# An expert loop in blocks of 256 rows in place of 384

### Which function is being tuned?

```python
x = x + tanh(g_xattn[0]) * xattn(layernorm(x), ctx, ctx, ...)
x = x + tanh(g_ffn[0]) * ffn(layernorm(x), router_w, router_b, up, down)

def ffn(x, router_w, router_b, expert_up, expert_down):
    probs = softmax(x_flat @ router_w + router_b)
    top_w, top_idx = top_k(probs, 2)
    comb = sum(top_w[..., None] * one_hot(top_idx, 8), axis=1)
    for e in range(8):
        h = gelu(x_flat @ expert_up[e].T)          # 128 -> 512
        output += comb[:, e:e + 1] * (h @ expert_down[e].T)
```

### Which lines change?

A block has 256 rows in two parts. Block buffer, transposed copy, hidden rows, padding, row buffers and index columns shrink with it, and there are two output banks. The number of turns is computed by division by two in place of three. Nothing else changes.

```diff
-PARTS = 3
-TRIO = PARTS * P
-THIRD_OF_512 = 171.0
-ROOM = ROWS + TRIO
-MOST_TURNS = (ROWS + TRIO - 1) // TRIO
+PARTS = 2
+PAIR = PARTS * P
+HALF_OF_512 = 256.0
+ROOM = ROWS + PAIR
+MOST_TURNS = (ROWS + PAIR - 1) // PAIR
...
-        hidden = rows_sb[:, 0:FC * TRIO].rearrange("p (c r) -> p c r", c=FC)
+        hidden = rows_sb[:, 0:FC * PAIR].rearrange("p (c r) -> p c r", c=FC)
...
-        blkT = sb("blkT", [P, 2, TRIO], F32R)
+        blkT = sb("blkT", [P, 2, PAIR], F32R)
...
-        down_bank = [bank[4], bank[5], bank[7]]
+        down_bank = [bank[4], bank[5]]
...
-                    load_block(i * TRIO + e * ROOM)
+                    load_block(i * PAIR + e * ROOM)
...
-                        nc.scalar.activation(hidden[:, c], bank[c][:, 0:TRIO], ACT.Gelu).then_inc(gelu_ok, 1)
+                        nc.scalar.activation(hidden[:, c], bank[c][:, 0:PAIR], ACT.Gelu).then_inc(gelu_ok, 1)
...
-            chain.step(nc.vector.tensor_scalar(turns_i[:], parts_i[:], float(PARTS - 1), THIRD_OF_512, ALU.add, ALU.mult))
+            chain.step(nc.vector.tensor_scalar(turns_i[:], parts_i[:], float(PARTS - 1), HALF_OF_512, ALU.add, ALU.mult))
...
-                nc.vector.tensor_copy(blkT[:, LEAD], bank[6][:, 0:TRIO]).then_inc(blk_lead, 1)
+                nc.vector.tensor_copy(blkT[:, LEAD], bank[6][:, 0:PAIR]).then_inc(blk_lead, 1)
                 dve.wait_ge(blk_lead, g + 1)
-                nc.vector.tensor_tensor(blkT[:, REST], bank[6][:, 0:TRIO], blkT[:, LEAD].bitcast(F32), ALU.subtract).then_inc(blkT_ok, 1)
+                nc.vector.tensor_tensor(blkT[:, REST], bank[6][:, 0:PAIR], blkT[:, LEAD].bitcast(F32), ALU.subtract).then_inc(blkT_ok, 1)
...
-                            m = mm(bank[c][:, 0:TRIO], up_parts[e % AHEAD][:, w_part, c * P:(c + 1) * P], blkT[:, r_part],
+                            m = mm(bank[c][:, 0:PAIR], up_parts[e % AHEAD][:, w_part, c * P:(c + 1) * P], blkT[:, r_part],
```

More of the change, by code:

```diff
@@ L275, in pad_expert @@
                 at = sp.value_load(end_at[0:1, e:e + 1], min_val=e * ROOM, max_val=e * ROOM + ROWS)
-                sp.dma_start(rec[bass.ds(at, TRIO), :].rearrange("(h p) c -> p h c", p=P), pad_rec[:]).then_inc(pads_in[e], 16)
+                sp.dma_start(rec[bass.ds(at, PAIR), :].rearrange("(h p) c -> p h c", p=P), pad_rec[:]).then_inc(pads_in[e], 16)
             for e in range(PADDED_AHEAD):
@@ L281, in load_block @@
             def load_block(at):
-                sp.dma_start(blk[:], rec[bass.ds(at, TRIO), :].rearrange("(h p) c -> p h c", p=P)).then_inc(blk_in, 16)
+                sp.dma_start(blk[:], rec[bass.ds(at, PAIR), :].rearrange("(h p) c -> p h c", p=P)).then_inc(blk_in, 16)
             done = 0
@@ L1176 @@
     rec = nc.dram_tensor("records", (NE * ROOM, REC), F32).ap()
-    halves = nc.dram_tensor("halves", (2 * (ROWS + TRIO), P), F32).ap()
+    halves = nc.dram_tensor("halves", (2 * (ROWS + PAIR), P), F32).ap()
     flamingo_block(nc, *args, rec, halves, y)
```

### What did one profiled run look like?

One profiled execution on the slowest core, in us unless ns is written; L12 is line 12 of the kernel. 1 busy time (PEld: TensorE's weight loads), 2 busy tenths in 40 slices (PEclk: granted clock), 3 DMA queues, 4 the chain that ended last, 5 costly groups with the idle time before them and its releaser, 6 DMA issues.

```text
span 487.3 us, 14089 instructions
## 1 busy us (share of the span) xinstructions
PE 425.7 (87%) x4502; PEld 329.2 (68%) x4502; DVE 328.1 (67%) x1127; ACT 308.5 (63%) x890; POOL 259.5 (53%) x313
## 2 busy tenths in 40 slices
PE   2988799999999999999999996907999999999900
PEld 2554466666666676766667664806999999999900
DVE  3798365878888798887988895822556564454553
ACT  1687888989898898988989894611433433434300
POOL 5456743442467385673856817670565555555520
PEclk9999899999999999999999998655999999999975
DMA  4429300000000000000100001122333334232559
GB/s 125 130 87 275 115 1 3 2 2 3 1 25 23 6 30 13 17 29 0 35 12 17 30 3 54 41 88 64 91 90 109 90 83 120 72 93 73 148 175 287
DMA packets 43137, 32.42 MB, mean 67 GB/s; under 512 B 4464, under 2 KB 38768, under 8 KB 43104
## 3 DMA queue, kind: packets, MB, share of 16 engines
q1 hardware_dynamic: 38528, 22.30, 16.8%
q0 software_dynamic: 4576, 9.71, 5.7%
HBM read 18.50 MB, written 13.50 MB: 66 GB/s over the span
## 4 chain that ended last, share of the span: by engine, by line
PE 78%; DVE 6%; DMA 5%; ACT 3%; issue 3%; POOL 2%; SPq 1%; POOLq 0%; DVEq 0%; ACTq 0%
PE bank L1026 14%; PE bank L1014 13%; PE bank L1153 13%; PE bank L1004 11%; PE bank L1144 11%; PE bank L1000 6%; PE bank L1129 2%; PE bank L1041 2%; DMA halves<-probs,ids 2%; PE bank L1034 2%; POOL records L398 1%; DMA KT<-halves 1%; DVE rows_sb L627 1%; PE bank L1043 1%; PE bank L961 1%
## 5 line engine op out<-in xcount | busy, mean ns | idle before, releaser
L518 ACT ACTIVATE probs<-bank,nmax 128x128 f32<-128x128 f32 x512 | 143.8, 396 | 23.0 <-DVE nmax L665 23.0
L462 POOL DMA_INDIRECT halves<-probs,ids x75 | 72.6, 967 | 68.0 <-DVE probs L924 51.9
L665 DVE TENSOR_REDUCE nmax<-bank 128x4 f32<-128x512 f32 x128 | 83.0, 687 | 37.8 <-PE bank L1004 34.9
L599 ACT ACTIVATE rows_sb<-bank 128x384 f32<-128x384 f32 x100 | 49.1, 491 | 93.0 <-PE bank L1144 90.8
L398 POOL DMA_INDIRECT records<-record,places x64 | 63.8, 996 | 50.5 <-DVE places L789 34.8
L541 ACT COPY probsT<-bank 128x512 f32<-128x512 f32 x128 | 75.8, 618 | 7.5 <-PE bank L1014 5.7
L1153 PE MATMUL bank<-KT,rows_sb 128*128 128x128 f32 x600 | 71.8, 277 | 0.0
L1014 PE MATMUL bank<-ident,probs 128*128 128x128 f32 x512 | 71.0, 283 | 0.0
L1153 PEld LDWEIGHTS bank<-KT,rows_sb 128*128 128x128 f32 x600 | 69.7, 194 | 0.0
L1014 PEld LDWEIGHTS bank<-ident,probs 128*128 128x128 f32 x512 | 55.8, 142 | 17.9 <-issue 17.9
L1004 PE MATMUL bank<-Kx,Qx 32*128 32x512 f32 x384 | 61.8, 425 | 0.0
(11 more groups left out here) (162 smaller groups left out, 640.2 us busy)
## 6 DMA issues: line engine op xcount, KB each, us to landing
w_raw<-records SPq DMA_DIRECT2D x26, 207.0 KB, 2.8
x_all<-in_x SPq DMA_DIRECT2D x8, 256.0 KB, 2.9
rows_sb<-in_ctx SPq DMA_DIRECT2D x8, 256.0 KB, 3.1
down_raw<-in_L_ffn_expert_down SPq DMA_DIRECT2D x1, 2048.0 KB, 16.2
QT<-halves SPq DMA_DIRECT2D x8, 256.0 KB, 6.2
KT<-halves SPq DMA_DIRECT2D x8, 256.0 KB, 4.8
out<-x_all SPq DMA_DIRECT2D x8, 256.0 KB, 4.2
records<-pad_rec SPq DMA_DIRECT2D x8, 207.0 KB, 3.2
```

Source lines behind the costliest of these rows:

```text
L462: nc.gpsimd.indirect_dma_start(halves[:, :], bass.IndirectOffsetOnAxis(ids[:, part:part + 1].bitcast(U32), 0), y[:, part, :], None).then_i ...
L518: e = nc.scalar.activation(probs[:, p, h], bank[g][:, (h - HG * g) * P:(h - HG * g + 1) * P], ACT.Exp, bias=nmax[:, p, h:h + 1])
L665: nc.vector.tensor_reduce(nmax[:, p, HG * g:HG * g + HG], bank[g][:].rearrange("p (h k) -> p h k", h=HG), AX.X, ALU.max, negate=True).then ...
```

### What were the times without the change?

| what | value |
|---|---|
| time, median of 3 (lowest, highest) | 486.12 us (485.94, 486.23) |
| the profiled execution's own time | 489.06 us |
| its span | 487.3 us |
| mean granted TensorE clock | 0.946 |
| expert loop, first to last up product | 333.3 to 460.4 us |
| block loads | 26 (25 turns, one more at the end) |
| loads between the refills of padding, in order of experts | 3, 3, 3, 3, 3, 2, and 9 for the last two with the one more |
| scatters of rows in the loop | 75, 968 ns each on GpSimd |
| Gelu | 100 of 128x384, 491 ns |
| TensorE matmuls, busy share of the span | 87% |

### What was predicted before the run?

The prediction took the wait for scatters to land, with VectorE shared, to hold each turn at 3.8 us; 36 turns make 137 us, 10 us more, less about 1 us at the end: 494.5 us, range 481 to 509.

### What happened to the run time?

Slower: a run takes 2.8% more time than it did.

| | before | after |
|---|---|---|
| time, median of 4 (lowest, highest) | 486.06 us (485.94, 486.23) | 501.19 us (498.59, 502.3) |
| the profiled execution's own time, its span | 489.06, 487.3 us | 502.3, 500.4 us |
| turns of the expert loop | 25 | 36 |
| start of the first to start of the last up matmul | 333.3 to 460.4 us | 332.8 to 473.2 us |
| from there to the first load of the second sums | 11.1 us | 11.5 us |

The kernel became slower: ratio 1.0283, 95% interval 1.025 to 1.0316. Of the 13.1 us between the two spans, 13.3 us lie between the first and the last up product (127.1 against 140.4 us); what comes ahead of the loop and behind it differs by half a microsecond or less. The granted TensorE clock was 0.98 of full speed over the loop in both executions, so the clock does not explain the difference.

The account below looks back on a forecast made before the run.

Parts of the forecast that it names:

- ring through the scatter: Expert loop: a part's row buffer and indices are free only once its scatter has landed; about 3.7 us, over 3.5.
- The number of turns: Expert loop: about 68 parts, two at a time, need 33 to 39 turns, most likely 36, in place of 25.
- TensorE's own turn: Matmuls of a 256-row turn in the expert loop: 3.4 us plus 0.1 us whatever the rows, 3.5 us.
- the gain from less padding: Expert loop: padding shrinks; 36 turns at 3.5 us would take 126 us, a draw with 127.
- The second ring, through the one block buffer: Load of the next block into the single buffer: landing, transposes, weights copy, next issue; some 3.5 us or a little under.
- the landing: Term of the block load's ring: 2.8 us until the load has landed, a little under with fewer bytes.
- The average turn: Expert loop: 3.8 us taken for each of 36 turns, 137 us in all.
- its sharing of VectorE: Expert loop: the rings share VectorE, so a turn was taken as 3.8 us where the scatter's ring takes about 3.7.
- The end: After the expert loop: the last block has one scatter fewer, giving back about 1 us.
- The other side: Expert loop: scatters land faster than shown, TensorE sets 3.4 us turns, 36 take 122 us, kernel 480 us; faster given 0.17.

### Why was the prediction right?

The direction was right, and 501.19 us lies in the range of 481 to 509, 6.7 us over the 494.5 us that were named. The mechanism was the one named, a turn held by the landing of its scatters; the average turn was taken too short. Step by step:

**The main cause: a ring through the scatter.** The prediction said that a part's row buffer and index column are free only when the scatter has landed, that this ring takes 3.7 us, and that a turn of 256 rows can't be shorter than it. The steady turn measured 3.68 to 3.70 us. That this ring is the main cause is shown by two runs: with three sets of row buffers and index columns in place of one the kernel of 256 rows fell from 501.2 to 489.8 us and its steady turn to 3.41 us, and the same edit left the kernel of 384 rows where it was (485.7 against 486.2 us, ratio 0.9989, 0.9968 to 1.0009). So of the 15.1 us that the change cost, 11.4 went with the ring (9.9 of 13.8 if one goes by the ratios to the kernel before, 1.0283 and 1.0079). It is a matter of latency: from issue to the indices written anew it took 2.43 us before the change and 2.50 us after it, for the same 64 KB of a part in either kernel, while the time in which it had to happen fell by a third. In the kernel before there was less room than 3.7 us in 5.09 suggests:

```profile
392.50 0.34 DVE L924 TENSOR_SCALAR probs<-bank,meta 128x128 f32<-128x128 f32 x1
...
397.52 0.35 DVE L924 TENSOR_SCALAR probs<-bank,meta 128x128 f32<-128x128 f32 x1 [0.23 <-PE bank L1153]
```

The rows of the third part were done at 392.84 and their scatter started at 394.70, 1.86 us later and not 0.8, as the scatters of the two other parts went first; it had landed at 397.13, and the buffer was written again at 397.52, after a wait of 0.23 us for TensorE. That ring was open by about a quarter of a microsecond.

The Trainium skill ("DMA: Bandwidth & Descriptors", section "Anatomy of one DMA — SWDGE (gpsimd) path") puts the fixed part of such a DMA at about 2.0 us, most of it the wait for the confirmation of the last write. The trace agrees as to the size: 2.5 us from issue to reuse, 64 KB moved; it does not show the parts.

**The number of turns.** Forecast 36 as the likeliest, from about 68 parts of 128 rows; it is 36.

**TensorE's own turn.** Forecast 3.5 us (3.4 and 0.1 for what does not shrink); with three sets of row buffers, so that no scatter is waited for, it is 3.41 us. The share that does not shrink was smaller than supposed. 36 turns of 3.41 us would be 123 us, against 127 for 25 of 5.09, so the gain from less padding would be some 4 us. That is an estimate; no kernel here got it.

**The second ring, through the one block buffer.** This is the load of the next block, which can start only when the block before is transposed. It was put at 3.5 us, as a floor beside the first. It does not hold the steady turn: with the one block buffer kept and only the scatters freed, the turn was 3.41 us, and in the changed kernel TensorE waited 2.3 us in all for loads between 345 and 470 us. One of its terms was too large, the landing, put at the 2.8 us of the larger block or a little under: a load of 256 rows landed in 2.19 us. The load does show at the borders between experts, where the padding's refill and the register loads come ahead of the next load.

**The average turn, the step that was mis-sized.** The sum took 3.8 us, the ring and 0.1 for its sharing of VectorE, for all turns. Measured over the loop it is 3.97 us, which on 36 turns is the 6 us that the prediction was short. The steady turn was right at 3.7, but few turns are steady: most of the two turns behind a border between experts take 3.4 to 3.6 us, and the turn at a border takes more. At four borders VectorE splits the up weights of a later expert (0.42 and 0.69 us) between the last rows and the next turn, and as VectorE's order is part of the ring, that is no longer free: 5.0 to 5.3 us. Without a split a border takes 4.3 and 4.4 us. With all splits made before the loop the kernel took 497.4 us, 3.8 us less (2.6 by the ratios). With three sets of buffers the same removal took 489.8 to 489.0 us, which the intervals don't separate; by the traces the turns around the four borders became shorter by 1.8 us in all, and by 3.6 us where there was one set of buffers, so about half of what the split cost, it cost through the ring. The rest of the 6 us no run took apart. Three things show in the trace of the changed kernel: the entry of each expert's loop; one turn of 5.1 us at a border without a split, whose scatter left 2.2 us after its rows were written, for no reason that the trace shows; and 3.8 to 3.9 us a turn in the seventh expert, where most landings took 2.6 to 2.7 us in place of 2.4 to 2.5.

**What remains.** With three sets of buffers and the splits made before the loop the kernel takes 489.0 us, still 0.47% more than before (0.24% to 0.71%), although TensorE's turns alone would make it faster. The chain of waits leaves TensorE at the borders between experts, for register loads, the refill of padding and the load of the next first block. In the kernel of 384 rows with the same restructured loop these are there too and are hidden by the turn of 5.1 us. That they make up all of the rest is argued from the chain and was not run by itself, and part of them is the experiment's own code.

**The end.** About 1 us was to come back, as the last block has one scatter fewer. Nothing did: from the last up product to the second loads 11.5 us passed, and 11.1 before. In the changed kernel the last turns still wait lap by lap in the ring, and there two landings took 3.62 and 5.04 us, while the loads of the first sums were under way; in the kernel before one took 6.21 us there. What the scatter fewer is worth beside that was not separated.

**The other side**, 480 us if scatters landed faster than the trace before showed and TensorE set the turn, did not come: from issue to landing it took 2.4 to 2.5 us in the steady turns, as read, and 2.2 to 3.2 us over the loop.

### What carries over to other kernels?

Making a block smaller shortens the work of a turn but not the latencies in it. List every buffer that is given back only by a DMA's completion, add up its ring from the trace (write, the wait behind other DMAs of the same engine, issue, landing, write again), and compare it with the new turn, not the old; if it is longer, the buffers must grow in number as the block shrinks in size. And when such a ring closes through an engine that had slack, everything that this engine does in its order, here a split of weights once per expert, comes onto the path too.

### What did the runs show of the hardware?

GpSimd with a memset of 16 numbers to a partition and a wait for it ahead of each indirect DMA issued one every 1.89 us in place of every 1.26: the memset took 0.12 us, and the next indirect DMA started 0.79 us behind it, in place of 0.30 us behind another indirect DMA. The same 0.79 us stand between VectorE's last write and the scatter in the changed kernel. So the short instruction and the wait for it, put between two scatters, cost some 0.6 us of GpSimd's time and not 0.12; what each of the two costs by itself was not run.
